# A mixture-of-experts tile loop whose gated product is kept in the up product's PSUM bank

## The chip, the cores and the metric

The kernel runs on one core of a Trainium2 chip. The metric is the device time of one execution in microseconds; the time before is a median of three runs. One further execution was taken by the hardware profiler, and all rows of the trace come from it.

## The reference, cut to what matters

32 images of 3 x 96 x 96 are cut into patches, embedded, given two leading tokens (38 rows of 256 each), and sent through one transformer layer: layer norm, 16-head causal attention, residual, layer norm, and a mixture of 8 experts of which each token takes its best 2. The change is in the experts:

```python
gate = jax.nn.silu(jnp.einsum('bsd,edm->ebsm', residual, W_gate) + b_gate[:, None, None, :])
up = jnp.einsum('bsd,edm->ebsm', residual, W_up) + b_up[:, None, None, :]
hidden = gate * up
expert_out = jnp.einsum('ebsm,emd->ebsd', hidden, W_out) + b_out[:, None, None, :]
output = jnp.einsum('bse,ebsd->bsd', expert_weights, expert_out)
```

Here d is 256 and m is 512. All is fp32. Matrix products are made of three passes each: a factor is split into a high part in the type fp32r and a low part, which is the factor less its high part, and high x high, high x low and low x high are summed.

## The kernel before, in words

Embedding, attention and the router run first, in groups of 8 images, until about 345 us. The router's scatter has by then put each token's normed row into a DRAM tensor `Xs`, in regions by expert. The rest of the kernel is a loop over tiles of 384 rows: 9 tiles here, one for each expert and a second one for expert 2. It is written in raw engine programs that meet by semaphores; no scheduler moves anything. The chunks of a tile are the MK = 4 slices of 128 of the 512 hidden columns, m = 0 to 3.

- TensorE (`tile`, L1141): for each m the gate product into `bank[m % 2]` (6 matmuls of 384 columns, by way of `three`, L903 to L905), then the up product into `bank[2 + m % 2]` (another 6). After the four chunks come the six transposes of the next tile's rows (`rows`, L1118) into banks 7 and 0, and then `outputs` (L1128): for each m, for each of three 128-row parts, three matmuls of 256 columns into banks 4 to 6. The up product of chunk m waits for `s_hid` (L1148): the product of chunk m - 2 must have been read out of that bank. The outputs of chunk m wait for its high and its low part (L1132, L1133).
- ScalarE (`tile`, L874): for each m the activation `gact` from the gate bank (L867), then the high part `hTh` of the product (L872). After the chunks, the high parts of the next tile's rows (L861), and the store of the tile's result, a DMA (L880). Between two experts it makes the high parts of the gate and up weights of the expert after next (L852, two instructions) ahead of the next tile's first activation.
- VectorE (`tile`, L1487): for each m `hidden` (L1474), which is (up + bias) x activation, written to `hid[m % 2]` in SBUF, then `hidden_lo` (L1479), which is `hid` less `hTh`, written to `hTl`. After the chunks, the low parts of the next tile's rows (L1466) and the output bias (L1485). Between two experts it makes the high part of the output weights (L1461).
- GpSimd: for experts 2 to 7 the low parts of the three weights (`split_lo`, L668, an SBUF to SBUF subtraction of 128 x 1024), then the load of the expert after next. This falls in the tile that follows ScalarE's L852. At the end it issues 24 gathers (L729): 12 after the tiles of experts 0 to 6 are stored, 12 after all are.

The two semaphores of the handover start with a credit of two (`s_hid` and `s_hThi`), so that chunks 0 and 1 wait for nothing of this tile.

```python
for m in range(MK):
    pe.wait_ge(s_silu, 4 * j + m + 1)
    gate_or_up(bank[m % 2], Wgh[k], Wgl[k], m, s_g)
    pe.wait_ge(s_hid, 4 * j + m + 1)
    gate_or_up(bank[2 + m % 2], Wph[k], Wpl[k], m, s_u)
```

Of the kernel before, what the change touches and what calls it, by code (L numbers as in the profile page):

```python
# [5 lines left out]
F32 = mybir.dt.float32  # L6
# [4 lines left out]
ALU = mybir.AluOpType  # L11
ACT = mybir.ActivationFunctionType
AX = mybir.AxisListType

P = 128
# [36 lines left out]
TILE = 3 * P  # L52
# [5 lines left out]
def vit_tower(nc, x, cls_tok, tok_W, tok_b, tok_class, tok_pos, w_q, w_k, w_v, w_u, b_u,  # L58
# [14 lines left out]
    with ctx:  # L73
        def sb(name, shape, dt=F32, where=ctx):
            return where.enter_context(nc.sbuf_tensor(name, shape, dt))

        def sem(name):
            return ctx.enter_context(nc.semaphore(name))
# [92 lines left out]
        brows = sb("brows", [P, P])  # L171
        bcols = sb("bcols", [P, 2 * EXPERTS * MK])
        gact = [sb(f"gact{i}", [P, TILE]) for i in range(2)]
        hid = [sb(f"hid{i}", [P, TILE]) for i in range(2)]
        nbc = sb("nbc", [P, EXPERTS, MAXNT])
        st8 = sb("st8", [P, EXPERTS, EXPERTS])
        sb("unused", [P, 176])
        Woh, Wol = (sb(n, [P, EXPERTS, MK * EMB], F32R) for n in ("Woh", "Wol"))
        bo = sb("bo", [P, EXPERTS, EMB])
        xs = sb("xs", [P, 3, EMB])  # L180
# [1 line left out]
        hTh, hTl = (sb(n, [P, MK, TILE], F32R) for n in ("hTh", "hTl"))  # L182
# [2 lines left out]

        bank = [ctx.enter_context(nc.psum_tensor(f"bank{i}", [P, 512], F32)) for i in range(8)]
        mmb, tpb = bank[0:5], bank[5:8]


        s_carrier = sem("s_carrier")  # L190
# [75 lines left out]
        s_hid = sem("s_hid")  # L266
        s_hThi = sem("s_hThi")
        s_hTlo = sem("s_hTlo")
# [228 lines left out]
        def all_bounds(eng):  # L497

            firsts = [eng.value_load(tab[0:1, 0, e:e + 1], min_val=e, max_val=MAXTILES - 1) for e in range(1, EXPERTS)]
            return [0] + firsts + [eng.value_load(tab[0:1, 1, EXPERTS - 1:EXPERTS], min_val=EXPERTS, max_val=MAXTILES)]  # L500
# [43 lines left out]
        def load_w(eng, n):  # L544
            w, _, _, src = WA[n]
            eng.dma_start(src.rearrange("p (k n) -> p k n", k=w.shape[0] // P),
                          w.rearrange("(k p) n -> p k n", p=P)).then_inc(s_wa[n], 16)
# [65 lines left out]
        def _(pool):  # L613
# [80 lines left out]
            def weights_lo(n):  # L694
                _, wh, wl, src = WA[n]
                pool.wait_ge(s_wahi, n + 1)
                pool.tensor_tensor(flat(wl), src, flat(wh).bitcast(F32), ALU.subtract).then_inc(s_walo2, 1)
# [38 lines left out]
        def _(act):  # L736
            def weights_hi(n):
                _, wh, _, src = WA[n]
                act.wait_ge(s_wa[n], 16)
                act.activation(flat(wh), src, ACT.Copy).then_inc(s_wahi, 1)  # L740
# [128 lines left out]

            def hidden_hi(j, m):  # L870
                act.wait_ge(s_hid, 4 * j + m + 3)
                act.activation(hTh[:, m, :], hid[m % 2][:], ACT.Copy).then_inc(s_hThi, 1)  # L872

            def tile(j, e, row):  # L874
                for m in range(MK):
                    gate(j, e, m)
                    hidden_hi(j, m)
                rows_hi(j + 1)
                act.wait_ge(s_ysb, 3 * j + 4)
                act.dma_start(Xs[bass.ds(row, TILE), :].rearrange("(t p) e -> p t e", p=P), ysb[:]).then_inc(s_yst, 16)  # L880
# [14 lines left out]
        def _(pe):  # L895
# [5 lines left out]
            def three(dst, a_hi, a_lo, b_hi, b_lo, first, last):  # L901

                pe.matmul(dst, a_hi, b_hi, start=first, stop=False)  # L903
                pe.matmul(dst, a_hi, b_lo, start=False, stop=False)  # L904
                return pe.matmul(dst, a_lo, b_hi, start=False, stop=last)  # L905
# [207 lines left out]
            def rows(n):  # L1113

                pe.wait_ge(s_xs, n * 16 + 16)
                for k, b in enumerate((bank[7], bank[0])):
                    for t in range(3):
                        ins = pe.transpose(b[:, t * P:(t + 1) * P], xs[:, t, k * P:(k + 1) * P], ident[:])  # L1118
                    ins.then_inc(s_bT, 1)

            def gate_or_up(dst, wh, wl, m, done):
                for k in range(EK):
                    f = slice(m * P, (m + 1) * P)
                    ins = three(dst[:, 0:TILE], wh[:, k, f], wl[:, k, f], bTh[:, k, :], bTl[:, k, :],
                                k == 0, k == EK - 1)
                ins.then_inc(done, 1)

            def outputs(j, e):  # L1128
                pe.wait_ge(s_ysb, 3 * j + 1)
                pe.wait_ge(s_wlo, e * 3 + 3)  # L1130
                for m in range(MK):
                    pe.wait_ge(s_hThi, 4 * j + m + 3)  # L1132
                    pe.wait_ge(s_hTlo, 4 * j + m + 1)  # L1133
                    for t in range(3):
                        v, f = slice(t * P, (t + 1) * P), slice(m * EMB, (m + 1) * EMB)
                        ins = three(bank[4 + t][:, 0:EMB], hTh[:, m, v], hTl[:, m, v], Woh[:, e, f], Wol[:, e, f],
                                    m == 0, m == MK - 1)
                        if m == MK - 1:
                            ins.then_inc(s_y, 1)

            def tile(j, e):  # L1141
                k = e % 2
                pe.wait_ge(s_bThi, 2 * j + 2)
                pe.wait_ge(s_bTlo, 2 * j + 2)
                for m in range(MK):
                    pe.wait_ge(s_silu, 4 * j + m + 1)
                    gate_or_up(bank[m % 2], Wgh[k], Wgl[k], m, s_g)
                    pe.wait_ge(s_hid, 4 * j + m + 1)  # L1148
                    gate_or_up(bank[2 + m % 2], Wph[k], Wpl[k], m, s_u)
                pe.wait_ge(s_silu, 4 * j + 5)  # L1150
                rows(j + 1)
                outputs(j, e)
# [9 lines left out]
            for e in range(EXPERTS):  # L1162
                pe.wait_ge(s_wlo, e * 3 + 2)
                with pe.Fori(at[e], at[e + 1]) as j:
                    tile(j, e)
# [3 lines left out]
        def _(dve):  # L1169
# [299 lines left out]
            def hidden(j, e, m):  # L1469
                dve.wait_ge(s_u, 4 * j + m + 1)  # L1470
                dve.wait_ge(s_silu, 4 * j + m + 3)
                dve.wait_ge(s_hThi, 4 * j + m + 1)
                c = (EXPERTS + e) * MK + m
                dve.scalar_tensor_tensor(out=hid[m % 2][:], in0=bank[2 + m % 2][:, 0:TILE], scalar=bcols[:, c:c + 1],  # L1474
                                         in1=gact[m % 2][:], op0=ALU.add, op1=ALU.mult).then_inc(s_hid, 1)

            def hidden_lo(j, m):
                dve.wait_ge(s_hThi, 4 * j + m + 3)
                dve.tensor_tensor(hTl[:, m, :], hid[m % 2][:], hTh[:, m, :].bitcast(F32), ALU.subtract).then_inc(s_hTlo, 1)  # L1479

            def add_bo(j, e):
                dve.wait_ge(s_yst, 16 * j + 1)
# [4 lines left out]
            def tile(j, e):  # L1487
                for m in range(MK):
                    hidden(j, e, m)
                    hidden_lo(j, m)  # L1490
                rows_lo(j + 1)
                add_bo(j, e)
# [2 lines left out]
            dve.wait_ge(s_bo, 16)  # L1495
            dve.wait_ge(s_bcols, 1)
            dve.sem_inc(s_hid, 2)
            dve.sem_inc(s_ysb, 1)
            at = all_bounds(dve)
            for e in range(EXPERTS):  # L1500
# [4 lines left out]
            for k in range(2):  # L1505
                for b in range(BLOCKS):
# [3 lines left out]
                    else:  # L1510
# [3 lines left out]
                                             scalar=wst[0:n, g + 1, k, s:s + 1], in1=H[0:n, b, :],  # L1514
# [29 lines left out]
```

## Time and profile before

| | us |
|---|---|
| median of three runs | 511.72 |
| lowest, highest | 511.43, 513.33 |
| the profiled execution | 515.74 |
| its span, first to last instruction | 513.7 |
| mean granted TensorE clock, share of full | 0.93 |
| TensorE matmuls busy | 427.3 (83%) |
| VectorE, ScalarE, GpSimd busy | 267.5, 215.1, 166.4 |
| the loop over tiles, about | 348 to 481 |
| gathers, weighted sum and store of the result, after it | 481 to 514 |

An engine's row of busy time is a sum over stages with different limits; the loop over tiles is one stage of them, some 26% of the span. In the timeline rows below the first number is the start in the span, the second the duration. A chunk's matmuls follow each other faster than their own durations, since they are pipelined.

### The profile page before, as it was taken

What the parts mean: (1) busy time and instruction counts of PE and PEld (TensorE: products, weight loads), DVE (VectorE), ACT (ScalarE), POOL (GpSimd) and SP (SyncE); (2) the same over time, 40 slices, a digit from 0 to 9 for tenths busy, and PEclk for the clock granted to TensorE, in tenths of its full rate; (3) what the DMA queues carried; (4) which work ended last, traced back from release to release, by engine and by line L of the source; (5) the groups of instructions that cost most, each with busy time, mean ns of one, the idle gap of its engine ahead of it and who ended that gap; (6) DMA issues with size and microseconds to landing.
All of it is one profiled execution on the core that took longest, in us unless ns stands there. A gap on an engine that the chain in (4) does not pass through costs nothing.

```text
span 513.7 us, 10068 instructions
## 1 busy us (share of the span) xinstructions
PE 427.3 (83%) x3145; PEld 390.7 (76%) x3145; DVE 267.5 (52%) x805; ACT 215.1 (42%) x556; POOL 166.4 (32%) x153
## 2 busy tenths in 40 slices
PE   2779999999999999999999988319999999989400
PEld 1768889988898988889978877309998988989400
DVE  3761565622766623747414665523566476665532
ACT  2365762436653436634246564102443434444100
POOL 3133051200042100222000547151454167552873
PEclk9979999999999999999999998657999999999855
DMA  7999820000210000013300100237155133312334
GB/s 184 365 367 369 289 89 6 3 1 0 69 49 0 0 0 0 18 31 106 139 1 1 51 3 2 82 89 268 63 186 184 61 138 124 119 53 72 96 102 116
DMA packets 36081, 50.03 MB, mean 97 GB/s; under 512 B 5284, under 2 KB 29189, under 8 KB 35906
## 3 DMA queue, kind: packets, MB, share of 16 engines
q1 hardware_dynamic: 23614, 29.85, 17.5%
q0 software_dynamic: 7824, 15.21, 9.6%
q10 hardware_dynamic: 4612, 4.59, 2.8%
q8 instruction: 16, 0.26, 0.2%
q14 instruction: 15, 0.12, 0.1%
HBM read 29.11 MB, written 20.48 MB: 97 GB/s over the span
## 4 chain that ended last, share of the span: by engine, by line
PE 50%; issue 20%; DVE 10%; ACT 7%; POOL 6%; DMA 4%; SPq 2%; ACTq 1%; DVEq 0%; POOLq 0%
PE bank L903 10%; PE bank L905 9%; PE bank L904 9%; PE bank L989 8%; PE bank L1013 5%; POOL raws L729 5%; PE bank L1000 3%; DVE hid L1474 3%; ACT hTh L872 2%; DMA X<-in_x_dram 2%; PE bank L984 2%; PE bank L1025 1%; ACT gact L867 1%; DVE ysb L1485 1%; ACT Wph L852 1%
## 5 line engine op out<-in xcount | busy, mean ns | idle before, releaser
L651 POOL DMA_INDIRECT Xs<-xn,pos_i x30 | 33.8, 1126 | 125.9 <-DVE pos_i L1283 118.3
L1369 DVE TENSOR_REDUCE rowmax<-bank 114x4 f32<-114x456 f32 (+1 forms) x48 | 27.6, 576 | 57.4 <-PE bank L989 55.4
L813 ACT ACTIVATE PP<-bank,nmax 114x114 f32<-114x114 f32 (+1 forms) x192 | 50.5, 356 | 7.6 <-DVE nmax L1373 7.6
L1479 DVE TENSOR_TENSOR hTl<-hid,hTh 128x384 fp32r<-128x384 f32 x36 | 38.2, 1061 | 21.3 <-ACT hTh L872 21.3
L989 PEld LDWEIGHTS bank<-KT,QT 64*114 64x114 f32 (+1 forms) x384 | 37.8, 165 | 10.7 <-issue 10.7
L989 PE MATMUL bank<-KT,QT 64*114 64x114 f32 (+1 forms) x384 | 45.8, 259 | 0.0
L1013 PE MATMUL bank<-V,PP 114*114 114x65 f32 (+1 forms) x384 | 41.7, 253 | 0.0
L668 POOL TENSOR_TENSOR Wgl<-raws,Wgh 128x1024 fp32r<-128x1024 f32 x8 | 19.2, 2395 | 63.2 <-ACT Wgh L852 58.6
L1013 PEld LDWEIGHTS bank<-V,PP 114*114 114x114 f32 (+1 forms) x384 | 39.4, 173 | 0.0
L872 ACT ACTIVATE hTh<-hid 128x384 fp32r<-128x384 f32 x36 | 18.9, 526 | 47.9 <-DVE hid L1474 47.9
L1474 DVE SCALAR_TENSOR_TENSOR hid<-bank,bcols,gact 128x384 f32<-128x384 f32 x36 | 22.1, 613 | 28.4 <-ACT gact L867 16.4
L802 ACT ACTIVATE V<-bank 114x512 f32<-114x512 f32 (+1 forms) x24 | 14.3, 597 | 47.5 <-PE bank L905 47.5
L903 PE MATMUL bank<-Woh,hTh 128*128 128x256 f32 x108 | 31.7, 294 | 2.1 <-DVE hTl L1479 2.1
L729 POOL DMA_INDIRECT raws<-Xs,posy_i x24 | 28.1, 1170 | 16.6 <-issue 16.6
L823 ACT ACTIVATE PP<-bank 114x456 f32<-114x456 f32 (+1 forms) x48 | 24.4, 509 | 19.3 <-PE bank L1000 19.2
L904 PE MATMUL bank<-Wol,hTh 128*128 128x256 f32 x108 | 30.5, 283 | 0.0
L905 PE MATMUL bank<-Woh,hTl 128*128 128x256 f32 x108 | 30.5, 283 | 0.0
L903 PE MATMUL bank<-bTh,Wph 128*128 128x384 f32 x72 | 25.2, 351 | 5.2 <-DVE hid L1474 5.2
L903 PE MATMUL bank<-Wuh,OTh 128*114 128x256 f32 (+1 forms) x96 | 27.9, 291 | 1.9 <-DVE OTl L1207 1.9
L904 PE MATMUL bank<-Wul,OTh 128*114 128x256 f32 (+1 forms) x96 | 27.4, 285 | 0.0
L905 PE MATMUL bank<-Wuh,OTl 128*114 128x256 f32 (+1 forms) x96 | 27.3, 284 | 0.0
L678 POOL TENSOR_TENSOR rstd<-veps,minus_half 114x1 f32<-114x1 f32 (+1 forms) x12 | 7.8, 647 | 59.9 <-DVE veps L1305 59.9
(192 smaller groups left out, 1274.1 us busy)
## 6 DMA issues: line engine op xcount, KB each, us to landing
Xs<-zero SPq DMA_DIRECT2D x1, 12288.0 KB, 40.2
X<-in_x_dram SPq DMA_DIRECT2D x24, 144.0 KB
xs<-Xs SPq DMA_DIRECT2D x9, 384.0 KB, 4.5
Xs<-ysb ACTq DMA_DIRECT2D x9, 384.0 KB, 3.5
raws<-in_L_ffn_W_gate_dram POOLq DMA_DIRECT2D x6, 512.0 KB, 5.1
raws<-in_L_ffn_W_up_dram POOLq DMA_DIRECT2D x6, 512.0 KB, 6.0
raws<-in_L_ffn_W_out_dram POOLq DMA_DIRECT2D x6, 512.0 KB, 6.8
QT<-in_L_attn_w_q_dram SPq DMA_DIRECT2D x1, 1024.0 KB, 8.4
```

The costliest lines, as they stand in the source:

```text
L651: pool.indirect_dma_start(out=Xs, out_offset=bass.IndirectOffsetOnAxis(ap=pos_i[0:NS[s], k, s:s + 1], axis=0), in_=xn2[0:NS[s], s, :], in_ ...
L729: pool.indirect_dma_start(out=gath[k][0:n, b, :], out_offset=None, in_=Xs, in_offset=bass.IndirectOffsetOnAxis(ap=posy_i[0:n, b // NSUB, k ...
L813: ins = act.activation(Pr[0:n, r, h * n:(h + 1) * n], T.bank_of(("S", i))[0:n, h * n:(h + 1) * n], ACT.Exp, bias=nmax[0:n, r, h:h + 1], sc ...
L872: act.activation(hTh[:, m, :], hid[m % 2][:], ACT.Copy).then_inc(s_hThi, 1)
L903: pe.matmul(dst, a_hi, b_hi, start=first, stop=False)
L904: pe.matmul(dst, a_hi, b_lo, start=False, stop=False)
L905: return pe.matmul(dst, a_lo, b_hi, start=False, stop=last)
L989: ins = pe.matmul(dst[0:n, h * n:(h + 1) * n], QT[r, half * 4 + h, t], KT[r, half * 4 + h, t], start=False, stop=(h == 3))
L1013: ins = pe.matmul(T.bank_of(use)[0:n, h * (HD + 1):(h + 1) * (HD + 1)], PT[0:n, r, h * n:(h + 1) * n], V[0:n, s, (half * 4 + h) * 2 + par, :],
L1369: dve.tensor_reduce(rowmax[0:n, r, :], T.bank_of(use)[0:n, 0:4 * n].rearrange("p (h k) -> p h k", h=4), AX.X, ALU.max).then_inc(s_rm, 1)
L1474: dve.scalar_tensor_tensor(out=hid[m % 2][:], in0=bank[2 + m % 2][:, 0:TILE], scalar=bcols[:, c:c + 1], in1=gact[m % 2][:], op0=ALU.add, o ...
L1479: dve.tensor_tensor(hTl[:, m, :], hid[m % 2][:], hTh[:, m, :].bitcast(F32), ALU.subtract).then_inc(s_hTlo, 1)
```

## The change

The product no longer goes to an SBUF tile. `hid[0]` and `hid[1]` become views of the first 384 columns of banks 2 and 3, the banks in which the up products of even and odd chunks are made. VectorE's L1474 reads the up product there and writes the gated product over it. ScalarE's high part (L872) and VectorE's low part (L1479) read the bank. Since the bank is now in use until the low part is taken, TensorE's up product of chunk m waits for the low part of chunk m - 2 (`s_hTlo`) and no longer for the product alone; `s_hTlo` gets the credit of two, and the outputs' count for it rises by two. VectorE's own wait on `s_hThi` ahead of the product goes, as TensorE's wait covers it. The placeholder `unused` grows by what `hid` took, so that the tensors from `Woh` on keep their addresses. No instruction is added to or taken from the loop, and none changes its place.

```diff
-        hid = [sb(f"hid{i}", [P, TILE]) for i in range(2)]
-        sb("unused", [P, 176])
+        sb("unused", [P, 944])
+        hid = [b[:, 0:TILE] for b in bank[2:4]]
...
-                act.activation(hTh[:, m, :], hid[m % 2][:], ACT.Copy).then_inc(s_hThi, 1)
+                act.activation(hTh[:, m, :], hid[m % 2], ACT.Copy).then_inc(s_hThi, 1)
...
-                    pe.wait_ge(s_hTlo, 4 * j + m + 1)
+                    pe.wait_ge(s_hTlo, 4 * j + m + 3)
...
                     gate_or_up(bank[m % 2], Wgh[k], Wgl[k], m, s_g)
-                    pe.wait_ge(s_hid, 4 * j + m + 1)
+                    pe.wait_ge(s_hTlo, 4 * j + m + 1)
                     gate_or_up(bank[2 + m % 2], Wph[k], Wpl[k], m, s_u)
...
                 dve.wait_ge(s_silu, 4 * j + m + 3)
-                dve.wait_ge(s_hThi, 4 * j + m + 1)
                 c = (EXPERTS + e) * MK + m
-                dve.scalar_tensor_tensor(out=hid[m % 2][:], in0=bank[2 + m % 2][:, 0:TILE], scalar=bcols[:, c:c + 1],
+                dve.scalar_tensor_tensor(out=hid[m % 2], in0=hid[m % 2], scalar=bcols[:, c:c + 1],
                                          in1=gact[m % 2][:], op0=ALU.add, op1=ALU.mult).then_inc(s_hid, 1)
...
-                dve.tensor_tensor(hTl[:, m, :], hid[m % 2][:], hTh[:, m, :].bitcast(F32), ALU.subtract).then_inc(s_hTlo, 1)
+                dve.tensor_tensor(hTl[:, m, :], hid[m % 2], hTh[:, m, :].bitcast(F32), ALU.subtract).then_inc(s_hTlo, 1)
...
             dve.sem_inc(s_hid, 2)
+            dve.sem_inc(s_hTlo, 2)
```

## Rows read from the trace of the kernel before

**Rows 1.** The page, busy time, share of the span and instructions by engine.

```profile
PE 427.3 (83%) x3145; PEld 390.7 (76%) x3145; DVE 267.5 (52%) x805; ACT 215.1 (42%) x556; POOL 166.4 (32%) x153
```

**Rows 2.** Windows: stretch, length, busy PE PEld DVE ACT POOL, clock, DMA share, GB/s.

```profile
363.61:467.44 103.83, 96.50 (x632) 92.49 (x631) 66.66 (x98) 45.38 (x82) 53.29 (x30) 1.00 0.33 115
378.67:393.76 15.09, 13.82 (x92) 13.20 (x91) 9.99 (x15) 6.75 (x12) 9.62 (x6) 1.00 0.47 163
393.76:407.06 13.30, 13.30 (x92) 13.27 (x91) 6.79 (x14) 4.86 (x10) 0.00 (x0) 1.00 0.35 121
452.13:467.44 15.31, 13.99 (x92) 13.15 (x91) 9.97 (x15) 6.75 (x12) 7.41 (x3) 1.00 0.17 53
```

**Rows 3.** Who waited for whom, 350 to 480 us: total us, times, longest.

```profile
PE bank L903 <- DVE hid L1474: 5.2, 6, 1.0
PE bank L903 <- DVE hTl L1479: 2.1, 6, 0.4
```

**Rows 4.** Groups by line, 346 to 481 us: busy us, mean ns, idle before.

```profile
L1479 DVE TENSOR_TENSOR hTl<-hid,hTh 128x384 fp32r<-128x384 f32 x36 | 38.2, 1061 | 21.3 <-ACT hTh L872 21.3
...
L1474 DVE SCALAR_TENSOR_TENSOR hid<-bank,bcols,gact 128x384 f32<-128x384 f32 x36 | 22.1, 613 | 28.4 <-ACT gact L867 16.4 <-PE bank L905 11.9
...
L872 ACT ACTIVATE hTh<-hid 128x384 fp32r<-128x384 f32 x36 | 18.9, 526 | 47.9 <-DVE hid L1474 47.9
...
L1466 DVE TENSOR_TENSOR bTl<-bank,bTh 128x384 fp32r<-128x384 f32 x20 | 10.2, 550 | 9.3 <-ACT bTh L861 9.3
...
L861 ACT ACTIVATE bTh<-bank 128x384 fp32r<-128x384 f32 x20 | 8.7, 479 | 16.3 <-PE bank L1118 16.2
```

**Rows 5.** One line's instructions, L1479: duration ns min/median/max.

```profile
L1479 DVE TENSOR_TENSOR hTl<-hid,hTh x36: 557/559/2612, 353.7 to 477.3; 128x384 fp32r<-128x384 f32 x36
```

**Rows 6.** Timeline of VectorE in the tile from 378.67: start, duration.

```profile
383.84 2.61 DVE L1479 TENSOR_TENSOR hTl<-hid,hTh 128x384 fp32r<-128x384 f32 x1 [0.59 <-ACT hTh L872]
386.38 0.60 DVE L1474 SCALAR_TENSOR_TENSOR hid<-bank,bcols,gact 128x384 f32<-128x384 f32 x1
387.58 1.53 DVE L1479 TENSOR_TENSOR hTl<-hid,hTh 128x384 fp32r<-128x384 f32 x1 [0.59 <-ACT hTh L872]
```

**Rows 7.** Timeline of GpSimd in the same tile.

```profile
383.64 2.40 POOL L668 TENSOR_TENSOR Wpl<-raws,Wph 128x1024 fp32r<-128x1024 f32 x1
386.00 2.68 POOL L668 TENSOR_TENSOR Wol<-raws,Woh 128x1024 fp32r<-128x1024 f32 x1
```

**Rows 8.** Groups by line, whole span, shapes kept apart, VectorE: another subtraction in SBUF.

```profile
L1195 DVE TENSOR_TENSOR Wql<-QT,Wqh 128x1024 fp32r<-128x1024 f32 x2 | 2.4, 1221 | 0.5 <-ACT Wqh L740 0.5
```

**Rows 9.** Timeline of TensorE in the same tile: first gate, up 2, up 3.

```profile
378.67 0.33 PE L903 MATMUL bank<-bTh,Wgh 128*128 128x384 f32 x1
...
383.87 0.34 PE L903 MATMUL bank<-bTh,Wph 128*128 128x384 f32 x1
...
387.04 0.44 PE L903 MATMUL bank<-bTh,Wph 128*128 128x384 f32 x1 [0.92 <-DVE hid L1474]
387.32 0.34 PE L904 MATMUL bank<-bTl,Wph 128*128 128x384 f32 x1
```

**Rows 10.** Timeline of ScalarE: that tile's first three, and two later tiles' first activation.

```profile
382.04 0.56 ACT L867 ACTIVATE gact<-bank,bcols 128x384 f32<-128x384 f32 x1
383.28 0.53 ACT L872 ACTIVATE hTh<-hid 128x384 fp32r<-128x384 f32 x1 [0.68 <-DVE hid L1474]
383.71 0.56 ACT L867 ACTIVATE gact<-bank,bcols 128x384 f32<-128x384 f32 x1
...
410.36 0.56 ACT L867 ACTIVATE gact<-bank,bcols 128x384 f32<-128x384 f32 x1
...
455.73 0.57 ACT L867 ACTIVATE gact<-bank,bcols 128x384 f32<-128x384 f32 x1
```

**Rows 11.** Timeline of GpSimd: last weight split, and the first gather.

```profile
459.67 2.70 POOL L668 TENSOR_TENSOR Wol<-raws,Woh 128x1024 fp32r<-128x1024 f32 x1
...
471.99 1.21 POOL L729 DMA_INDIRECT raws<-Xs,posy_i  x1 [9.62 <-issue]
```

## The prediction

> **What bounds the kernel now.** I read the page first: TensorE is busy 83% of the span [rows 1], so a gain must come out of the idle sixth or out of slow matmuls. The change touches only the loop over tiles, so I cut that loop at the first gate matmul of each tile [rows 2]. The tile from 393.76 takes 13.30 us and its matmul engine is busy for all of it: that is the pace of a tile that waits for nothing. The tile from 378.67 takes 15.09 us with 13.82 busy. The seven tiles from 363.61 to 467.44 take 103.83 us, and seven undisturbed ones would take 7 x 13.30 = 93.10, so 10.73 us are lost, in six tiles: those in which GpSimd splits weights (9.62 us of GpSimd in the disturbed tile, none in the other). The granted clock is 1.00 in all four windows, so none of it is the clock.
>
> The list of waits says what TensorE waits for there: six times the product, L1474, and six times the low part, L1479 [rows 3]. Both are symptoms. The groups by line give L1479 a mean of 1061 ns [rows 4], but its minimum and median are 557 and 559 and its longest is 2612 [rows 5]: 38.2 us of busy time less 36 x 0.559 is 18.1, or 3.0 for each of the six tiles, in two long ones each. The timelines show why. The low part that starts at 383.84 lasts 2.61 us, to 386.45; GpSimd's subtraction runs from 383.64 to 386.04 [rows 6, 7]. The next starts at 387.58 and ends at 389.11; GpSimd's next subtraction ends at 388.68. Each low part begun inside a GpSimd subtraction ends only 0.41 to 0.43 us after it, as if it had been let in at its end. VectorE's product at 386.38 is begun inside the same GpSimd subtraction (386.00 to 388.68) and takes 0.60 us, which is no longer than its mean of 613 elsewhere [rows 4, 6, 7]. The two differ in their operands: the low part reads two SBUF tiles, the product reads a PSUM bank and one SBUF tile.
>
> **The change part by part.** No instruction is added, removed or moved; four things differ.
>
> 1. *The low part reads a bank and one SBUF tile.* L1466 is this same operation and shape in that form: 550 ns against 559 for the undisturbed L1479 [rows 4, 5]. Beside GpSimd the nearest row is the product at 386.38, which is not held up. I take 0.55 us everywhere. For the tile of 378.67 this removes 2.06 and 0.98 us from VectorE's chain. The Trainium skill, page "VectorE: DVE Perf Modes", section on the TRN2 errata, speaks against the change here: it charges VectorE 120 cycles of fixed cost for a PSUM source and 58 for an SBUF source, which at its 0.96 GHz would be an estimated 0.065 us more on each low part, and 0.4 us less gain over the six tiles. The trace disagrees, as 550 stands against 559.
>
> 2. *The high part reads the bank.* L861 is ScalarE's copy of that shape from a bank, 479 ns against 526 for L872 from SBUF [rows 4]: 0.05 us less.
>
> 3. *The product is written over its own input.* No row shows VectorE writing PSUM. From below, writing there may save what reading there saves ScalarE, 0.05 us; from above, reading and writing one bank might halve the rate: 384 elements more, each at the slope between a subtraction of 1024 and one of 384, (1221 - 559) / 640 = 1.03 ns [rows 5, 8], which is 0.40 us. I take nothing, as its two sides are those of the existing row but for the place of the output, and keep both ends.
>
> 4. *TensorE's up product of chunk m waits for the low part of chunk m - 2, not for the product.* This wait is new and it costs. Count from the tile's first gate matmul, 378.67 [rows 9]. Matmuls of 384 columns follow each other every 0.173 us (30 of them from 378.67 to 383.87), so a gate or an up product takes 1.04: up 2 is due at +5.20, gate 3 at +6.24, up 3 at +7.28. The high part of chunk 0 starts at +4.61 (383.28 [rows 10]); with 0.48 for it, 0.03 for the handover (383.28 + 0.53 to 383.84) and 0.55 for the low part, that ends at +5.67. TensorE starts again 0.06 after its releaser (386.38 + 0.60 to 387.04), so at +5.73: 0.53 late where the old wait was met in time. This start hangs on ScalarE, whose first activation comes at +3.37 after a disturbed tile (382.04) and at +3.30 after an undisturbed one (410.36, with 407.06 the tile's start [rows 2, 10]), because a late last chunk also delays VectorE's output bias and with it the store and the weights' high parts. That lateness goes with the long low parts, so I take 0.07 off: 0.46 late. The first matmul after a stall has its successor 0.28 behind it and not 0.173 (387.04, 387.32), another 0.11. Together **0.57 us** a tile.
>
>    Queued behind the wait are gate 3 and everything after it, 0.57 late. Nothing else waits anew: chunk 1's product can start when its activation ends (383.71 + 0.56, +5.60), its low part ends at about +7.3, and up 3 is due at +7.9. In the old order up 3 came at +8.37, 1.09 late, plus 0.11; the outputs' last chunk made the remaining 0.59 of 1.79. Now chunk 3's low part is ready at about +10.9 and is asked for at +12.8. In undisturbed tiles ScalarE is not held back by weights and chunk 0's low part is ready about 1 us before up 2, so nothing is added.
>
>    Expert 7's tile starts its first activation at 455.73, +3.60 [rows 10]: 0.3 later than the others, whatever the low parts do, and its length of 15.31 shows it [rows 2]. I leave 0.3 there.
>
> *The sum.* Lost now 10.73. Lost after the change 6 x 0.57 + 0.3 = 3.7. **Gain 7.0 us.** What is behind the loop moves with it: the first gather waits 9.62 us on the store of expert 6's tile while GpSimd has nothing to do since 462.37 [rows 11], and the later gathers wait for nothing else. The profiled execution would go from 515.74 to 508.7. It lies 4.0 above the median of the runs, and since the gain is absolute and lies in a stretch at full clock, I take the same 7.0 off the median: 511.72 - 7.0 = **504.7 us**.
>
> **The rivals.** *A, the forecast*, 504.7.
>
> *B, the product in place runs at half rate.* It would last 1.01 us. For it: no row shows VectorE writing a bank that it reads. Against: nothing. Chunk 0's low part and up 2 come 0.40 later still in each of six tiles, 2.4 us; up 3 has room for it (+8.1 against +8.3), and the 1 us of slack in undisturbed tiles holds. Gain 4.6: 507.1.
>
> *C, slower: the low part is still held up beside GpSimd.* What GpSimd shuts out might be the second input of a subtraction wherever the first lies; `hTh` is still in SBUF. Then TensorE's new wait is on exactly the long instruction. Chunk 0's low part ends at +7.78 (386.45), up 2 starts at +7.84, 2.64 late plus 0.11; chunk 1's ends at +10.44 (389.11), up 3, due at about +10.03, starts at +10.50, another 0.47 plus 0.11. Lost per tile 3.33 against 1.79 now, six times 1.54: 9.2 us slower, 520.9. It decides from where the stall at up 2 eats the present loss: 1.79 - 0.11 = 1.68 late, a low part of chunk 0 of about 1.7 us. Against it stands the product at 386.38, which reads `gact` from SBUF in the very place in which the low part reads `hTh`, inside a GpSimd subtraction, in 0.60. The Trainium skill, page "SBUF — State Buffer", section "Who interferes with whom", says that VectorE contends with GpSimd's reads if both its inputs are in SBUF and not if one is; by that rule too, C is unlikely.
>
> *D, the gain is made and lost again*: the end would be set by something that does not move, weights that arrive late or the gathers. Against it: GpSimd's 9.62 us of idle time ahead of the first gather. No change, about 511.7.
>
> *E, up 2 is not late*, because ScalarE and VectorE run the chain ahead faster than I add up. Then nearly all of the 10.7 goes: 501.0.
>
> **How the numbers follow.** A 0.75, B 0.11, E 0.05, D 0.04, C 0.05. About 0.5% (2.6 us) is what a measurement of this kernel can tell from no change. A, B and E lie beyond it, so faster 0.91, within 0.04, slower 0.05. The range: upward B at 507.1 and the 1.6 us by which the highest run stood above the median, rounded to 508.5; downward A less 0.3 for a shorter product, less 0.3 for the runs, and half of the way on to E, 502.5. That leaves out C, D and part of E.
>
> **What would show it.** Right: L1478 (the low part's new line) between 540 and 620 ns at its longest, also inside GpSimd's subtractions; GpSimd's third subtraction 2.4 and not 2.68, as nobody holds it up either; disturbed tiles of 13.8 to 13.9 us; TensorE waiting on the low part about six times 0.4 to 0.5 us, at up 2, and no more on the product; L1473 at 0.61. Wrong: a maximum of L1478 above 1 us (C); L1473 near 1.0 (B); disturbed tiles at 13.3 (E); tiles shorter but the first gather where it was (D).

## The result, and the profile after

The changed kernel took 507.06 us (median of four, 506.44 to 509.38) beside 512.53 for the kernel before: a ratio of 0.990, with a 95% interval of 0.9865 to 0.9934. Run again later, six executions beside eleven of the kernel before, its median was 506.28 to 514.06: 0.9847, interval 0.9803 to 0.989. The forecast was 504.7, in a range of 502.5 to 508.5, with 7.0 us to be gained; the two comparisons give 5.5 and 7.8 by their medians. The tile loop, which the change alone touches, can be read more sharply than that.

The windows view of the changed kernel, over the same stretches as [rows 2]: seven tiles (six of them disturbed, which means that GpSimd splits weights in them), one disturbed tile, the second tile of expert 2, and expert 6's (start:end, length, busy PE, PEld, DVE, ACT, POOL, granted clock, DMA share, GB/s).

```profile
363.65:460.76 97.11, 94.88 (x632) 92.49 (x631) 50.23 (x98) 44.49 (x82) 51.49 (x30) 1.00 0.35 123
377.60:391.56 13.96, 13.57 (x92) 13.21 (x91) 7.24 (x15) 6.63 (x12) 9.32 (x6) 1.00 0.50 174
391.56:404.85 13.29, 13.29 (x92) 13.25 (x91) 6.81 (x14) 4.73 (x10) 0.00 (x0) 1.00 0.40 136
446.56:460.76 14.20, 13.73 (x92) 13.16 (x91) 7.24 (x15) 6.62 (x12) 7.10 (x3) 1.00 0.17 57
```

103.83 us have become 97.11: 6.72 gained. The disturbed tile went from 15.09 to 13.96, the undisturbed one stayed. VectorE's busy time in the seven tiles fell from 66.66 to 50.23.

The low part by itself, against [rows 5] (duration ns min/median/max):

```profile
L1478 DVE TENSOR_TENSOR hTl<-bank,hTh x36: 557/558/560, 353.8 to 470.6; 128x384 fp32r<-128x384 f32 x36
```

The longest of 36 fell from 2612 ns to 560. The timelines of VectorE and GpSimd in one disturbed tile, against [rows 6, 7]: the low part at 382.74 begins inside GpSimd's subtraction of 382.57 to 384.94 and is done in 0.56.

```profile
382.74 0.56 DVE L1478 TENSOR_TENSOR hTl<-bank,hTh 128x384 fp32r<-128x384 f32 x1 [0.56 <-ACT hTh L872]
383.21 0.62 DVE L1473 SCALAR_TENSOR_TENSOR bank<-bank,bcols,gact 128x384 f32<-128x384 f32 x1
```

```profile
382.57 2.37 POOL L668 TENSOR_TENSOR Wpl<-raws,Wph 128x1024 fp32r<-128x1024 f32 x1
384.91 2.39 POOL L668 TENSOR_TENSOR Wol<-raws,Woh 128x1024 fp32r<-128x1024 f32 x1
```

GpSimd's second subtraction shown, 2.39, is also shorter than before (2.68): in the kernel before it met VectorE's two-SBUF low part, and now nothing adds those 0.28 us.

What TensorE waits for in the loop, against [rows 3] (total us, times, longest):

```profile
PE bank L903 <- DVE hTl L1478: 2.2, 6, 0.5
```

It is one stall a disturbed tile, at up 2 (the up product of chunk 2). TensorE's timeline in the tile from 377.60, against [rows 9]:

```profile
383.35 0.45 PE L903 MATMUL bank<-bTh,Wph 128*128 128x384 f32 x1 [0.39 <-DVE hTl L1478]
383.64 0.34 PE L904 MATMUL bank<-bTl,Wph 128*128 128x384 f32 x1
```

The groups by line, against [rows 4]:

```profile
L1473 DVE SCALAR_TENSOR_TENSOR bank<-bank,bcols,gact 128x384 f32<-128x384 f32 x36 | 22.5, 625 | 30.1 <-ACT gact L867 16.4 <-PE bank L905 13.7
L1478 DVE TENSOR_TENSOR hTl<-bank,hTh 128x384 fp32r<-128x384 f32 x36 | 20.1, 558 | 20.1 <-ACT hTh L872 20.1
L872 ACT ACTIVATE hTh<-bank 128x384 fp32r<-128x384 f32 x36 | 17.7, 492 | 32.4 <-DVE bank L1473 32.4
```

And the first gather, against [rows 11], comes 6.69 us sooner:

```profile
465.30 1.21 POOL L729 DMA_INDIRECT raws<-Xs,posy_i  x1 [8.81 <-issue]
```

The profiled spans differ by 6.4 (513.7 and 507.3). The stretch ahead of the loop is the same to 0.03 us, its first tile is 0.07 longer, the seven tiles give 6.72, and what follows takes 46.5 and not 46.3.

### The profile page after: what moved, and what is told of

Read it like the earlier page. It is cut to its first block, busy times and chain, and to the rows that moved or that the text cites. A ratio compares the mean times of both kernels' runs of the same rounds, so it can differ in the third digit from the quotient of the medians.

```text
span 507.3 us, 10033 instructions
## 1 busy us (share of the span) xinstructions
PE 426.0 (84%) x3145; PEld 391.1 (77%) x3145; DVE 251.2 (50%) x805; ACT 213.8 (42%) x556; POOL 164.9 (33%) x153
## 4 chain that ended last, share of the span: by engine, by line
PE 60%; issue 14%; POOL 7%; DVE 6%; ACT 5%; DMA 5%; ACTq 1%; SPq 1%; POOLq 0%; DVEq 0%
PE bank L903 13%; PE bank L905 12%; PE bank L904 12%; PE bank L989 8%; PE bank L1013 5%; POOL raws L729 5%; PE bank L1000 3%; PE bank L984 2%; DMA X<-in_x_dram 2%; PE bank L1025 1%; ACT Wph L852 1%; PE bank L1118 1%; PE bank L912 1%; DMA Xs<-xn,pos_i 1%; DVE xn L1412 1%
## 5 line engine op out<-in xcount | busy, mean ns | idle before, releaser
L989 PEld LDWEIGHTS bank<-KT,QT 64*114 64x114 f32 (+1 forms) x384 | 37.8, 165 | 10.7 <-issue 10.7
L1473 DVE SCALAR_TENSOR_TENSOR bank<-bank,bcols,gact 128x384 f32<-128x384 f32 x36 | 22.5, 625 | 30.1 <-ACT gact L867 16.4
L872 ACT ACTIVATE hTh<-bank 128x384 fp32r<-128x384 f32 x36 | 17.7, 492 | 32.4 <-DVE bank L1473 32.4
L1478 DVE TENSOR_TENSOR hTl<-bank,hTh 128x384 fp32r<-128x384 f32 x36 | 20.1, 558 | 20.1 <-ACT hTh L872 20.1
```

Source lines behind the costliest of these rows:

```text
L989: ins = pe.matmul(dst[0:n, h * n:(h + 1) * n], QT[r, half * 4 + h, t], KT[r, half * 4 + h, t], start=False, stop=(h == 3))
L1473: dve.scalar_tensor_tensor(out=hid[m % 2], in0=hid[m % 2], scalar=bcols[:, c:c + 1], in1=gact[m % 2][:], op0=ALU.add, op1=ALU.mult).then_i ...
L1478: dve.tensor_tensor(hTl[:, m, :], hid[m % 2], hTh[:, m, :].bitcast(F32), ALU.subtract).then_inc(s_hTlo, 1)
```

## The experiments

Each kernel's tile lengths are told from the first gate matmul of one tile to that of the next, in its profiled execution. "The seven tiles" are those of [rows 2], 103.83 us before. Ratios are to the kernel before, run beside it.

**The changed kernel again.** 

> The changed kernel once more, in more rounds, to size the gain. Forecast of the prediction: 7.0 us, a ratio of 0.986. Its own trace has seven tiles in 97.11 us against 103.83, 6.7 us, and the span 6.4; if what is behind the loop gives some of that back in every execution the ratio is 0.988 to 0.990, if the shortfall was drawn by the few executions it is 0.986 to 0.987. Low parts 0.56 us at their longest either way.

506.28 beside 514.06, ratio 0.9847 (0.9803 to 0.989). Seven tiles in 97.07 us, low parts 560 ns at their longest. Neither of the two readings that were set against each other is decided: the interval holds all of 0.986 to 0.989. What the trace adds is where executions differ. This one reaches the loop at 345.34 and not 347.43, and its first tile takes 15.08 and not 16.22:

```profile
345.34:360.42 15.08, 15.08 (x91) 14.72 (x92) 6.02 (x12) 4.72 (x10) 1.82 (x3) 0.90 0.68 245
```

That is a granted clock of 0.90 in the first tile (0.81 in the other execution) behind TensorE's wait of nearly 12 us for the first rows. The seven tiles at full clock repeat to 0.04 us; the 3.9 us between the spans 507.3 and 503.4 lie before them for the most part.

**GpSimd's subtractions left out, in both kernels.** The low parts of the weights of experts 2 to 7 are not made.

```diff
                 for j in range(2):
                     pool.wait_ge(s_whi_a, (e - 2) * 2 + j + 1)
-                    split_lo(e, e % 2, j)
+                    pool.sem_inc(s_wlo, 1)
                 pool.wait_ge(s_whi_d, e - 1)
-                split_lo(e, e % 2, 2)
+                pool.sem_inc(s_wlo, 1)
...
-... Woh[:, e, f], Wol[:, e, f],
+... Woh[:, e, f], Wol[:, e % 2, f],
```

> Kernel before without GpSimd's 18 subtractions for the weights of experts 2 to 7 (left out of the computation; the low parts of the output weights of experts 0 and 1 stand in, those of gate and up keep what experts 0 and 1 left). Theory (the long low parts are VectorE shut out while GpSimd reads SBUF): every L1479 0.56 us, disturbed tiles 13.3 us, 10.4 us faster than before, ratio 0.980, and 3.5 us faster than the changed kernel without them, since the new wait at up 2 is not there. Rival (the change is faster because its chain is shorter, bank reads and one wait less, whatever GpSimd does): still slower than the changed kernel without the subtractions.

> Changed kernel, the same 18 subtractions left out. Theory: nothing of its chain waits for GpSimd, so tiles of 13.9 us as with them, and the same time as the changed kernel, ratio to before 0.986 to 0.989; slower by 3 to 4 us than the kernel before without the subtractions. Rival: GpSimd still costs it something, then it is faster than the changed kernel by 1 us or more.

The kernel before without them: 503.92, ratio 0.9805 (0.9759 to 0.9851), seven tiles in 93.22. The changed one without them: 507.45, ratio 0.9859 (0.9814 to 0.9903), seven tiles in 97.08. The longest low part of the kernel before without the subtractions, and the windows of its seven tiles and of the changed kernel's:

```profile
L1479 DVE TENSOR_TENSOR hTl<-hid,hTh x36: 557/559/560, 352.8 to 464.5; 128x384 fp32r<-128x384 f32 x36
```

```profile
361.38:454.60 93.22, 93.22 (x632) 92.74 (x631) 49.50 (x98) 45.38 (x82) 8.63 (x12) 1.00 0.39 128
```

```profile
363.43:460.51 97.08, 94.87 (x632) 92.48 (x631) 50.23 (x98) 44.48 (x82) 8.65 (x12) 1.00 0.37 123
```

With the subtractions the changed kernel is the faster one by 6.7 us; without them it is the slower one by 3.9. So the whole gain of the change is freedom from GpSimd: where GpSimd is quiet, the kernel before has no stall to speak of that the shorter bank read and the removed wait could shorten. The changed kernel takes 97.1 us with or without the subtractions, which says that it no longer pays anything for them, and that the 3.9 us are the net price of keeping the product in the bank: in its trace, as in the changed kernel's, TensorE's only waits above 0.1 us are six at up 2, for the low part.

**The new wait alone.** The product stays in SBUF.

```diff
-                    pe.wait_ge(s_hTlo, 4 * j + m + 1)
+                    pe.wait_ge(s_hTlo, 4 * j + m + 3)
...
-                    pe.wait_ge(s_hid, 4 * j + m + 1)
+                    pe.wait_ge(s_hTlo, 4 * j + m + 1)
...
             dve.sem_inc(s_hid, 2)
+            dve.sem_inc(s_hTlo, 2)
```

> Kernel before with the change's new wait alone: up m waits for the low part of m - 2, the product stays in SBUF. Theory: TensorE now waits on the very low parts that GpSimd holds up; disturbed tiles 16.6 us, 9.2 us slower than before (the sum of rival C), ratio 1.018. Rival (the new wait is harmless or the low parts would be held up less if TensorE waits): ratio within 0.995 to 1.005.

529.0, ratio 1.0286 (1.0259 to 1.0313): 14.9 us slower, where rival C's sum gave 9.2. Two of the six disturbed tiles have the length of that sum, 13.30 + 3.33, within 0.12: 16.56 and 16.51. Three take 17.4 to 17.5, and one 19.01. The windows: a tile of the first kind, one of the second, the 3.4 us behind the stall in the second, and six behind the stall in the tile of 19.01.

```profile
364.06:380.62 16.56, 13.85 (x92) 13.18 (x91) 10.11 (x15) 6.75 (x12) 9.59 (x6) 1.00 0.37 117
380.62:398.04 17.42, 15.01 (x93) 14.66 (x91) 10.18 (x15) 6.85 (x12) 9.57 (x6) 0.90 0.47 154
388.40:391.80 3.40, 3.40 (x11) 3.40 (x12) 2.53 (x3) 1.23 (x3) 3.10 (x3) 0.54 0.02 5
471.00:477.00 6.00, 6.00 (x21) 5.90 (x21) 2.79 (x4) 2.10 (x4) 1.88 (x1) 0.51 0.00 0
```

TensorE's timeline at up 2 in the first of these tiles, and in the second:

```profile
371.82 0.45 PE L903 MATMUL bank<-bTh,Wph 128*128 128x384 f32 x1 [2.40 <-DVE hTl L1479]
...
388.40 0.69 PE L903 MATMUL bank<-bTh,Wph 128*128 128x384 f32 x1 [2.41 <-DVE hTl L1479]
388.88 0.52 PE L904 MATMUL bank<-bTl,Wph 128*128 128x384 f32 x1
```

After TensorE had stood for 2.41 us the granted clock was 0.54 for the next 3.4 us, near its lower level of 1.2 GHz, and matmuls that follow each other every 0.173 us came every 0.32. After the stall of 2.40 us in the tile from 364.06 the clock stayed at 1.00. So a stall of this length costs itself, and in four of six tiles here more: 0.9 us in three, and some 2.2 in expert 6's tile, which is about 0.3 longer for a reason of its own and in which the clock was at 0.51 from 471 to 477. Rival C had the mechanism right and left out what the lower clock adds. The seven tiles take 117.66 us, 13.8 more than before; with the 16.5 us of a tile at full clock for each of the six (and 0.3 for expert 6's), an estimated 9 of that are the stalls and 5 the clock.

**Fills in place of the subtractions**, in the kernel before: GpSimd then writes SBUF and reads nothing. The low parts of the weights of experts 2 to 7 are again not made.

```diff
-                    split_lo(e, e % 2, j)
+                    fill_lo(e, e % 2, j)
...
+            def fill_lo(e, k, j):
+                lo = expert_parts(e, k)[j][1][:].rearrange("p k n -> p (k n)").bitcast(F32)
+                pool.memset(lo, 0.0).then_inc(s_wlo, 1)
```

> Kernel before, GpSimd's 18 subtractions replaced by fills with zero of the same destinations (the low parts of the weights of experts 2 to 7 are left out of the computation). GpSimd then writes SBUF and reads nothing. If only its reads shut VectorE's second input out: every L1479 0.56 us even when it starts inside a fill, ratio 0.980. If any GpSimd access to SBUF does: a low part begun inside a fill ends 0.4 us after the fill, and the gain is smaller by what that costs; the fills are likely shorter than the 2.4 us of a subtraction, so the profile decides and not the time.

503.2, ratio 0.9794 (0.9765 to 0.9824), every low part at most 560 ns. It settles less than that looks: a fill takes 0.95 us, so that in the tile from 373.28 the three were nearly over when the first low part began, 0.2 us before the end of the last. A low part held to the end of that fill would have looked the same. So three fills were put in place of each subtraction, one behind the other:

> As m1, but each subtraction is replaced by three fills of the same destination one behind the other, since in m1 a fill took 0.95 us and the first low part began only 0.2 us before the last one's end. The fills now cover about 2.9 us for each of the three weights, so the first two or three low parts of a disturbed tile begin well inside a fill (the low parts of the weights of experts 2 to 7 are left out of the computation). If only GpSimd's reads of SBUF shut VectorE's second input out: every low part 0.56 us. If its writes do too: those begun inside a fill end 0.4 us after it, up to 1.4 us long.

The timelines of GpSimd and VectorE in one tile of that kernel (a single execution, 504.02 beside 516.91):

```profile
368.03 1.97 POOL L678 MEMSET Wpl<- 128x1024 f32 x2
370.06 0.96 POOL L680 MEMSET Wpl<- 128x1024 f32 x1
370.96 1.96 POOL L678 MEMSET Wol<- 128x1024 f32 x2
```

```profile
369.39 0.56 DVE L1490 TENSOR_TENSOR hTl<-hid,hTh 128x384 fp32r<-128x384 f32 x1 [0.59 <-ACT hTh L883]
...
371.08 0.56 DVE L1490 TENSOR_TENSOR hTl<-hid,hTh 128x384 fp32r<-128x384 f32 x1 [0.59 <-ACT hTh L883]
```

The one at 369.39 begins 0.6 us ahead of the end of a fill, the one at 371.08 0.8 us ahead; both have two SBUF inputs and both take 0.56. The longest low part of this kernel takes 632 ns; it is in the last tile, where no fill runs. So a GpSimd instruction that only writes SBUF does not hold the low part up, and one that also reads it does. The Trainium skill, page "SBUF — State Buffer", section "Who interferes with whom", has it so; these rows agree.

**The subtractions in quarters**, those for experts 2 to 7, in the kernel before.

```diff
...
+                n = 256
+                for i in range(1024 // n):
+                    a, b = i * n, (i + 1) * n
+                    ins = pool.tensor_tensor(lo[:, a:b], raw[k][:, j * 1024 + a:j * 1024 + b], hi[:, a:b].bitcast(F32),
+                                             ALU.subtract)
+                ins.then_inc(s_wlo, 1)
```

> Kernel before with each of the 18 subtractions cut into four of 256 columns. If VectorE is shut out to the end of the GpSimd instruction under way: no low part longer than 0.56 plus one quarter (0.7 us), so below 1.3 us, hid of chunk 1 in time for up 3, disturbed tiles 13.3 to 13.5 us, ratio 0.980 to 0.984, at or below the changed kernel without touching PSUM. If GpSimd keeps the port over its queue of instructions: low parts as long as before, ratio 1.0 or above.

505.87, ratio 0.9834 (0.9803 to 0.9865). One line's instructions, and the windows of the seven tiles:

```profile
L1487 DVE TENSOR_TENSOR hTl<-hid,hTh x36: 557/592/683, 353.4 to 466.5; 128x384 fp32r<-128x384 f32 x36
```

```profile
363.40:456.62 93.22, 93.22 (x632) 92.74 (x631) 50.80 (x98) 45.37 (x82) 67.23 (x84) 1.00 0.40 128
```

VectorE is let in between two GpSimd instructions, so a low part lasts 683 ns at most and TensorE never stands: 3.9 us better in the tiles than the change, with no PSUM bank held longer and no new wait. In whole executions the two can't be told apart, since their intervals overlap. GpSimd pays: 67.2 us busy and not 53.3, time in which it was idle and for which nobody in the seven tiles waits. The kernel with fills has the same 93.22 us in them and a median 2.7 us lower (503.2 beside 505.87); what makes that difference outside the seven tiles is not shown.

**ScalarE's weights early**, in the changed kernel and in the kernel before. The two high parts are made in an expert's last tile while ScalarE would wait for the output bias, and not after the store.

```diff
                 rows_hi(j + 1)
+                if e + 2 < EXPERTS:
+                    with act.If(j > at[e + 1] - 2):
+                        raw_there(act, e + 2)
+                        weights_hi(e + 2, 0)
+                        weights_hi(e + 2, 1)
                 act.wait_ge(s_ysb, 3 * j + 4)
...
-                if e + 2 < EXPERTS:
-                    raw_there(act, e + 2)
-                    weights_hi(e + 2, 0)
-                    weights_hi(e + 2, 1)
```

> Changed kernel, with ScalarE's high parts of the gate and up weights (L852, two of 1.05 us) made in an expert's last tile ahead of its wait for the output bias, in a branch taken for j = last, and not after the store. Theory (up 2 is late because the first activation of a tile after a change of expert comes at +3.3 us and not when gate 0 is done at +1.2): the first activation comes at about +1.3 in every tile, TensorE never waits for a low part, all tiles 13.3 us, 3.6 to 4.0 us less than the changed kernel, ratio to before 0.979. Rival (the stall at up 2 is the length of the chain product, high part, low part itself): tiles stay at 13.8 or more, no gain over the changed kernel.

> Kernel before with ScalarE's high parts of the weights made early as in v1. They come some 3.5 us sooner and with them GpSimd's first two subtractions. Theory: two-SBUF low parts begun inside a subtraction are still held up, by up to 2.1 us, but chunk 0 has more room; slower than v1 by what remains, 1 to 4 us for the six tiles, ratio to before 0.981 to 0.988. Rival (the change's gain and this one's are the same gain): equal to v1 within 0.5 us.

On the changed kernel: 503.73, ratio 0.9779 (0.9735 to 0.9824). On the kernel before: 504.23, ratio 0.9804 (0.9772 to 0.9835). The windows of the seven tiles of the one and of the other:

```profile
363.43:456.48 93.05, 93.05 (x632) 92.78 (x631) 51.24 (x98) 42.61 (x80) 52.60 (x30) 1.00 0.39 128
```

```profile
363.16:456.22 93.06, 93.06 (x633) 92.79 (x631) 62.49 (x98) 43.48 (x80) 54.06 (x30) 1.00 0.38 128
```

Both run all seven tiles with TensorE busy throughout, at the pace of 13.29 us. The first expectation's theory was right (its first activation comes at +1.6 and not +1.3): no stall is left at up 2, and the tiles give 4.06 us over the changed kernel; by the medians of the executions side by side it is 2.6. In the second expectation the loss of 1 to 4 us did not come, and the rival's equality within 0.5 us did. The theory's first half was right: on the kernel before, the low parts are still held up, as that kernel's timeline of VectorE shows,

```profile
380.10 1.31 DVE L1480 TENSOR_TENSOR hTl<-hid,hTh 128x384 fp32r<-128x384 f32 x1 [0.59 <-ACT hTh L872]
...
382.53 1.55 DVE L1480 TENSOR_TENSOR hTl<-hid,hTh 128x384 fp32r<-128x384 f32 x1 [0.59 <-ACT hTh L872]
```

but the chain starts so much sooner that TensorE never has to wait for them. The version that beats both kernels of this case is thus this one move; with it, the place of the product makes no difference that the tiles show.

## Why the prediction was right, and where it was off

*What bounds the kernel*: right. Of the 10.73 us lost in the seven tiles all but 0.12 disappear, to 93.22, when GpSimd's subtractions are left out.

*The low part, 0.55 us everywhere*: right, 558 ns with a maximum of 560. The Trainium skill's rule ("VectorE: DVE Perf Modes", the section on the TRN2 errata) that charges VectorE more for a PSUM source did not show: 558 against 559 from SBUF.

*The high part, 0.48 us*: 0.492. Reading the bank saves 0.034 and not 0.047; L861, from which the 0.479 came, itself reads 493 in the new trace, though the change does not touch it.

*The product in place, no change*: 625 ns and not 613. Rival B is out, since half the rate would have been 1.01 us. A cost of 0.012 is all that goes with writing the bank that is being read. It is no scatter: the four traces with the product in the bank, of three kernels, have 625 or 626 ns here and 491 to 493 for L861, all the others at most 616 and 480.

*The new wait, 0.57 us a tile*: the mechanism and the place (up 2, six times, nothing at up 3) were right, the size a little low. The tile from 377.60 shows up 2 starting at +5.75, 0.55 late and not 0.46, and 0.11 for the matmul after the stall. The disturbed tiles but the last lose 0.60 to 0.67. The 0.07 that I took off for an earlier first activation was wrong in its cause. It did not go with the long low parts: in the kernel before, the tiles from 422.08 and 437.13 follow disturbed tiles and have their first activation at +3.31 and +3.28; in the kernel before without the subtractions, the tiles that answer to those of [rows 10] keep +3.36 and +3.30. With the product and the high part 0.01 longer each, up 2 is 0.53 and 0.55 late in the first two disturbed tiles and 0.50 in the next three. The tile from 446.56 lost 0.90 and not 0.87; it answers to the one from 452.13, which the prediction calls expert 7's and which is expert 6's, with the splitting of expert 7's weights in it. Its 0.3 was right for the changed kernel but is not there whatever the kernel does: without the subtractions and the new wait it is 0.17 (the tile of 13.46 in the kernel before), where the third gate product waits for the first activation, and with ScalarE's weights early it is gone.

*The sum*: by the windows 97.11 - 7 x 13.30 = 4.0 us are still lost and not 3.7, so 6.7 are gained in the tiles and not 7.0. The term that was sized too low is the new wait. Behind the loop 0.3 of it is gone in the profiled execution.

*The same 7.0 off the median*: the first comparison gave 5.5 with an interval that reaches to 6.9, the second 7.8 with one that holds 7.0. Both hold 6.7. The time of 507.06 also lies within 0.1 us of rival B's 507.1. That is a coincidence: the kernel before came out 0.8 higher than at first and the first comparison gave 1.5 less than 7.0, while B's instruction of 1.01 us is nowhere; the time alone would have pointed to the wrong rival. Executions of one kernel differ by some 3 us ahead of the loop and in its first tile, which is enough for the difference between the two; the runs here do not take it apart further.

*Rival C*, which was given 0.05, is what happens if the wait is introduced and the low part stays in SBUF: 14.9 us slower. Its price of 9.2 was short by the clock, which no row of the kernel before showed after so short a stall.

*Rivals D and E*: the first gather moved by 6.69, so D is out; up 2 was late, so E is out. What E hoped for, nearly the whole 10.7 in the changed kernel, came with the earlier first activation.

What stays open: why the product, and with it ScalarE's reads of banks that the change does not touch, take 0.01 us longer in the kernels with the product in the bank, and why the clock fell in four of the six tiles of the kernel with the wait alone and not in the other two.

## What to carry to other kernels

A duration whose median is ordinary and whose maximum is several times that is a wait written as work; find what runs on the other engine beside the long ones. Where VectorE has two SBUF inputs and GpSimd reads SBUF in long instructions, put one input in PSUM, cut the GpSimd instructions, or start the chain sooner; here the last two cost less than the first, since holding a bank longer made a new wait that took back 3.9 of 10.6 us. And price a change as two parts, what it frees and what it holds: the runs without the subtractions told 10.6 freed from 3.9 held, where the change alone shows only the 6.7 between them.

## What the hardware showed that I had not expected

- Stalls of TensorE of the same length, 2.40 and 2.41 us, left the granted clock at 1.00 in one tile and brought 0.54 over the next 3.4 us in another. Of two of 2.34 us in the same kernel one left it at 1.00 and one brought 0.51.
- Cutting GpSimd's subtraction is not free for GpSimd: 2.40 us for 1024 columns, but 738 ns the piece of 256 for the first weight of each three (2.95 for four) and 896 and 899 for the other two, beside which the low parts run.
- It takes no second input to be held up. With ScalarE's weights early in the kernel before, VectorE's type conversion of 128 x 1024, SBUF to SBUF with one input, takes 1.73 us when it begins inside a GpSimd subtraction and not 0.68, as its timeline shows. And it runs the other way too: GpSimd's next subtraction, begun at 378.13 while the conversion runs, takes 2.87 us and not 2.40. In the changed kernel with the weights early the conversion keeps its 0.68, and the subtraction begun beside it takes 2.85. So moving the product alone does not take VectorE and GpSimd wholly out of each other's way.

```profile
377.00 1.73 DVE L1462 CAST Woh<-raws 128x1024 fp32r<-128x1024 f32 x1
```

```profile
378.13 2.87 POOL L668 TENSOR_TENSOR Wpl<-raws,Wph 128x1024 fp32r<-128x1024 f32 x1
```
